# Graph network on one core: edge steps of one tile of 128 edges instead of two, with table entries packed several to a loaded word

## The chip, the cores and the metric

The kernel runs on one core of a Trainium2 chip. The metric is the device time in microseconds (us) of one execution, as the median of several; 6682.52 us before the change.

## What is computed

Three graph attention layers over 6250 nodes and 200000 edges (sorted by destination), with 8 heads of 32 channels. For each edge a logit is made from a term of its source, one of its destination and, in the first two layers, one of its own 16 attributes; a softmax runs over the edges of each destination; the sources' rows are summed with these weights. After the third layer comes a feed-forward block.

```python
alpha = a_src[src] + a_dst[dst] + a_edge          # a_edge in the first two layers
alpha = leaky_relu(alpha, 0.2)
m = segment_max(alpha, dst)
ex = exp(alpha - m[dst])
denom = segment_sum(ex, dst)
out = segment_sum(xp[src] * (ex / denom[dst])[:, :, None], dst) + bias
...
out = out + gelu_tanh(layer_norm(out) @ ffn_w1 + ffn_b1) @ ffn_w2 + ffn_b2   # third layer
```

## The kernel before

**Tiles, steps, groups.** The sorted edges are cut into tiles of 128 edges, the nodes into 49 windows of 128. A step is a run of J tiles that belongs to one window; where a window begins within a step, that step stands twice, once for each window. G = 16 tiles make a group (a "macro" M in the code), so with J = 2 a group is S = 8 steps. 200000 edges are 782 steps of 256; 49 more for the windows' borders make 831, rounded up to a multiple of 8: STEPS = 832, T = 1664 tiles, MACROS = 104 groups in each of the three layers.

**The table.** `start` works out on the chip which window a step belongs to and writes it to row 0 of the table `m["of"]` (row 32 holds the step's first block of edges). The matmuls of `step_tables` make its entries as sums over the windows. In the edge loop each engine that needs a window loads table entries into registers (`windows_of`, two entries at a load) and works out an address from them.

**One group in the edge loop (`edges`).** GpSimd (POOL) gathers the rows of the 16 x 128 sources from DRAM with one indirect DMA a tile (L857) into one of three slots of `gbuf`; it may reuse a slot when the sums of three groups before are done. ScalarE (ACT) makes the one-hot matrices of edges against nodes (L872 to L891) and the exponentials. VectorE (DVE) and TensorE (PE) pass group M+1 to and fro while they work off group M:

- PE `logits` (L1071): 48 small products (16 tiles x 3 bf16 parts of `a_dst`, L1085), each with a right-hand side at an address worked out from the tile's window, at the end of a group and two groups ahead. The last one sets `pre_ready`.
- DVE `add_sources` (L1318, L1323): waits for `pre_ready` and for the group's gathers, makes `alpha`.
- PE `turn_logits` (L1104), DVE `tile_maxima` (two scans and `tails`), PE `move_ends` (L1108), DVE `carries`, PE `move_carries` (L1112, L1113), DVE `maxima` (L1355 to L1359, gives `mx`), PE `turn_maxima` (L1117), DVE `differences`, ACT `exponentials`.
- DVE `weigh` (L1293): the gathered rows times the exponentials, a quarter of a group at a time.
- PE `sums` (L1098): for each step one-hot times rows, J matmuls (of two passes each) added up in one PSUM bank. There are BANKS = 4 such banks (3 in the third layer), so step s has to wait until DVE has added step s - 4 to the result.
- DVE `add` (L1304): adds a step's bank to the rows of its window in `acc`, whose address comes from the table; each add waits for the one before it (`added`).

All engines run from an order written out by hand: `body(M)` on each engine places the sums (PE) and the adds (DVE), through `to(...)`, between the hops named above. PE does the sums of steps 0 and 1 before `turn_logits`, 2 and 3 before `move_ends`, 4 and 5 before `move_carries`, 6 before `turn_maxima`, 7 after it, and then `logits(M + 2)`. 49 times a layer (once for each window, in every second group or so) work on finished nodes is added; in the third layer the feed-forward block is spread over some groups (`ups`, `downs`). SyncE (SP) loads, for each group, the destinations (L760), one piece of the edge attributes a step (L771, first two layers), the links and a small table.

Of the kernel before, what the change touches and what calls it, by code (L numbers as in the profile page):

```python
# [6 lines left out]
I32 = mybir.dt.int32  # L7
# [18 lines left out]
J = 2  # L26
# [15 lines left out]
NO_NODE = 1 << 14  # L42
FF = 4 * F
# [43 lines left out]
def build(nc, A, out):  # L87
    with ExitStack() as ctx:
# [33 lines left out]
        m["of"] = sb("of", [33, STEPS], I32)  # L122
# [32 lines left out]
def start(nc, sem, A, m, d, psum):  # L155
# [14 lines left out]
    with ExitStack() as ctx:  # L170
# [60 lines left out]
        cuts = [(0, min(512, STEPS)), (min(512, STEPS), STEPS)]  # L231

        with nc.Block() as block:
# [123 lines left out]
            def _(dve):  # L357
# [55 lines left out]
                then(V.tensor_scalar(cw[:, :], m["pidx"][0:W, :], float(WINDOWS), None, ALU.subtract))  # L413
                ch.inc(V.tensor_scalar(cb[:, :], cb[:, :], float(PAD_BLOCK), None, ALU.subtract))
# [12 lines left out]
                for c, (a, b) in enumerate(cuts):  # L427
                    ch.inc(V.tensor_scalar(m["of"][0:1, a:b], psum[0:1, 5 + c, 0:b - a], float(WINDOWS), None, ALU.add))
                    ch.inc(V.tensor_scalar(m["of"][32:33, a:b], psum[32:33, 5 + c, 0:b - a], float(PAD_BLOCK), None,
                                           ALU.add))  # L430
# [106 lines left out]
            def _(pe):  # L537
# [33 lines left out]
                def step_tables():  # L571
                    for c, (a, b) in enumerate(cuts):
# [53 lines left out]
def edges(nc, sem, A, m, d, psum, l, out=None):  # L626
# [37 lines left out]
    with ExitStack() as ctx:  # L664
# [88 lines left out]
        with nc.Block() as block:  # L753
            @block.sync
            def _(sp):
                def load_macro(M):
# [6 lines left out]
                    if has_ea:  # L763
                        _, at = nc.values_load_multi_w_load_instructions(
                            m["of"][32:33, M * S:(M + 1) * S], engines=[ENG.SP], min_val=0, max_val=PAD_BLOCK)
# [513 lines left out]
            def _(dve):  # L1279
# [32 lines left out]

                def add_sources(M, between=None):
# [12 lines left out]
                def tile_maxima(M):  # L1326
# [3 lines left out]
                    ch.inc(V.tensor_tensor_scan(fwd, link[:, b, 0:P], psT, -BIG, ALU.add, ALU.max))  # L1330
# [166 lines left out]
                def body(M, ns, w):  # L1497
# [34 lines left out]
                    if more:  # L1532
                        add_sources(M + 1, lambda: to(1))
# [80 lines left out]
```

## Time and profile before

| | before |
|---|---|
| median of 3 runs | 6682.52 us (6682.09 to 6682.77) |
| profiled execution, its own time | 6674.01 us |
| its span | 6672.3 us |
| granted TensorE clock, mean | 0.824 |
| PE busy | 5200.3 us (78%) |
| DVE busy | 4348.2 us (65%) |
| ACT busy | 4155.3 us (62%) |
| POOL busy | 4769.5 us (71%) |
| POOL: gathers L857 | 4992 |
| PE: products L1085 | 14976 |
| DVE: adds L1304 | 2496 |

The span runs from the first to the last instruction of the profiled execution; what its own time has over it, 1.7 us, lies outside. An engine's busy share is a mean over the start, three edge loops and the gaps between them. Instructions that an engine's queue handles alone (loads into registers, register arithmetic, semaphores) are not in it; the trace shows them as PEldq, DVEq or SPq.

### The profile page before, as it was taken

How to read it: one execution, taken by the hardware profiler on the slowest of the kernel's cores; microseconds unless marked ns; L12 is line 12 of the kernel's file. 1: busy time of each engine (PE TensorE's matmuls, PEld its weight loads, DVE VectorE, ACT ScalarE, POOL GpSimd, SP SyncE). 2: the span in 40 equal slices, each digit the busy share in tenths (PEclk: the TensorE clock that was granted, in tenths of full speed). 3: DMA queues.
4: the chain of work that ended last, by engine and by line, in shares of the span. 5: the costliest groups of instructions: out<-in, count | busy, mean ns of one | idle time of the engine just before them, and what ended most of it. 6: DMA issues, size and time to landing. Idle time of an engine off the chain costs nothing. (4 is left out here: it accounts for less than half of the span.)

```text
span 6672.3 us, 133172 instructions
## 1 busy us (share of the span) xinstructions
PE 5200.3 (78%) x31689; PEld 3849.0 (58%) x31689; DVE 4348.2 (65%) x11815; ACT 4155.3 (62%) x8236; POOL 4769.5 (71%) x5032
## 2 busy tenths in 40 slices
PE   5677777777777578888878878768888888888887
PEld 4555555555555456555555555545666666666665
DVE  3566666666666466676666666656666777676665
ACT  3555555555555466666666666646666766666675
POOL 2777777777777577777777777757777777777773
PEclk8788888888888788887888888877888888888888
DMA  8555555555555455555555555545555555555453
GB/s 175 146 151 148 147 147 151 147 148 151 148 150 149 115 152 161 152 158 159 157 160 157 158 158 154 161 124 141 141 145 143 147 144 142 144 143 146 138 149 83
DMA packets 514259, 982.41 MB, mean 147 GB/s; under 512 B 133351, under 2 KB 313105, under 8 KB 513534
## 3 DMA queue, kind: packets, MB, share of 16 engines
q0 software_dynamic: 240336, 676.91, 37.8%
q1 hardware_dynamic: 266398, 290.22, 14.4%
q10 hardware_dynamic: 6800, 6.76, 0.4%
q8 instruction: 314, 5.14, 0.3%
q14 instruction: 411, 3.37, 0.2%
HBM read 926.23 MB, written 47.15 MB: 146 GB/s over the span
## 5 line engine op out<-in xcount | busy, mean ns | idle before, releaser
L857 POOL DMA_INDIRECT gbuf_e<-htab,src_t x4992 | 4747.9, 951 | 1778.9 <-issue 1500.4
L1098 PE MATMUL psum<-gbuf_e,onehot_e 128*128 128x264 f32 (+1 forms) x9984 | 3150.8, 463 | 84.3 <-DVE gbuf_e L1293 83.3
L1098 PEld LDWEIGHTS psum<-gbuf_e,onehot_e 128*128 128x128 f32 x9984 | 2175.1, 229 | 543.9 <-issue 92.4
L1293 DVE TENSOR_TENSOR gbuf_e<-gbuf_e,psum 128x1024 f32<-128x1024 f32 x1248 | 1495.4, 1216 | 222.5 <-ACT psum L897 204.8
L872 ACT ACTIVATE onehot_e<-iota,nd_t 128x128 f32<-128x128 f32 x4992 | 1496.2, 388 | 49.0 <-PE psum L1098 48.5
L1304 DVE TENSOR_TENSOR acc<-acc,psum 128x264 f32 (+1 forms) x2496 | 1064.5, 426 | 658.4 <-PE psum L1098 586.5
L1085 PE MATMUL psum<-a_dst,onehot_t_e 128*128 x14976 | 790.8, 170 | 82.8 <-issue 55.1
L1085 PEld LDWEIGHTS psum<-a_dst,onehot_t_e 128*128 128x128 bf16 x14976 | 701.6, 100 | 214.3 <-issue 111.0
L1104 PE MATMUL psum<-ident,alpha_e 128*128 128x128 f32 x312 | 126.5, 405 | 895.1 <-DVE alpha_e L1323 895.0
L887 ACT ACTIVATE onehot_t_e<-dl_e,pidx 128x2048 bf16<-128x2048 bf16 x312 | 621.5, 1992 | 255.3 <-DMA dl_e<-nd_dram 255.3
L897 ACT ACTIVATE psum<-dif_e 128x128 f32<-128x128 f32 x312 | 87.4, 280 | 1060.1 <-DVE dif_e L1368 1014.2
L1104 PEld LDWEIGHTS psum<-ident,alpha_e 128*128 128x128 f32 x312 | 52.9, 169 | 1035.0 <-DVE alpha_e L1323 1030.7
L1318 DVE TENSOR_TENSOR alpha_e<-psum,gbuf_e 128x128 f32<-128x128 f32 x312 | 116.2, 372 | 796.1 <-DMA gbuf_e<-htab,src_t 795.7
L878 ACT ACTIVATE onehot_e<-onehot_e 128x2048 f32<-128x2048 f32 x312 | 595.9, 1910 | 9.9
L891 ACT ACTIVATE onehot_t_e<-onehot_t_e 128x2048 bf16<-128x2048 bf16 x312 | 595.7, 1909 | 9.2
L945 ACT ACTIVATE row_e<-psum 128x264 f32<-128x264 f32 x98 | 38.3, 391 | 398.0 <-PE psum L1133 397.9
L1117 PE MATMUL psum<-ident,mx_e 128*128 128x128 f32 x312 | 104.2, 334 | 182.9 <-DVE mx_e L1359 181.6
L1171 PE MATMUL psum<-o_t_e,w_e 128*128 128x256 f32 (+1 forms) x800 | 229.7, 438 | 7.0 <-ACT g_e L1002 6.4
L1117 PEld LDWEIGHTS psum<-ident,mx_e 128*128 128x128 f32 x312 | 44.3, 142 | 302.0 <-DVE mx_e L1359 298.1
L1081 PE MATMUL psum<-webd,ea_e 128*128 128x64 f32 x832 | 163.5, 280 | 61.5 <-ACT onehot_t_e L891 37.4
L1189 PE MATMUL psum<-w_e,g_e 128*128 128x256 f32 x784 | 193.9, 392 | 0.0
L1133 PE MATMUL psum<-wx,h_t_e 128*128 128x272 f32 x392 | 188.7, 631 | 0.7 <-ACT h_t_e L929 0.7
(250 smaller groups left out, 4812.2 us busy)
## 6 DMA issues: line engine op xcount, KB each, us to landing
dl_e<-nd_dram SPq DMA_DIRECT2D x312, 512.0 KB
gbuf_e<-htab,src_t POOLq DMA_INDIRECT x4992
ea_e<-in_ea_b SPq DMA_DIRECT2D x1664, 16.0 KB
link_e<-link_dram SPq DMA_DIRECT2D x312, 64.5 KB
htab<-row_e SPq DMA_DIRECT2D x98, 132.0 KB
link_dram<-link SPq DMA_DIRECT2D x13, 516.0 KB, 18.1
htab<-row_s ACTq DMA_DIRECT2D x25, 264.0 KB
own_row_e<-htab SPq DMA_DIRECT2D x49, 132.0 KB
```

The lines of the kernel that those rows point to most:

```text
L857: pool.indirect_dma_start(out=gbuf[:, M % SLOTS, t, 0:ROW], out_offset=None, in_=d["htab"][l], in_offset=bass.IndirectOffsetOnAxis(ap=m["s ...
L872: last = X.activation(onehot[:, M % 2, t, :], m["iota"][:, :], ACT.Abs, bias=m["nd_t"][:, at:at + 1])
L878: X.activation(onehot[:, M % 2, :, :], onehot[:, M % 2, :, :], ACT.Relu, bias=1.0, scale=-1.0).then_inc(onehot_ready, 1)
L887: n = ch.inc(X.activation(onehot_t[:, b, :, :], dl[:, :, :], ACT.Abs, bias=m["pidx"][:, 0:1]))
L891: X.activation(onehot_t[:, b, :, :], onehot_t[:, b, :, :], ACT.Relu, bias=1.0, scale=-1.0).then_inc(onehot_t_ready, 1)
L1085: last = X.matmul(psA[:, t * H:(t + 1) * H], onehot_t[:, b, t, :], a3[:, bass.ds(w[t // J], 1), q, :].rearrange("p o h -> p (o h)"), start ...
L1098: last = X.matmul(psM[:, step % banks, 0:W], onehot[:, M % 2, t + j, :], gbuf[:, M % SLOTS, t + j, :], start=j == 0, stop=j == J - 1)
L1133: last = X.matmul(psN[:, 0:ROW + H], h_t[:, k, :], m["wx"][l + 1][:, k, :], start=k == 0 and l == 0, stop=k == KT - 1)
L1171: last = X.matmul(psum[:, pair_bank[c % 2], 0:n], w1[:, kk, c * P:(c + 1) * P], o_t[:, kk, 0:n], start=kk == 0, stop=kk == KT - 1)
L1189: last = X.matmul(psum[:, pair_bank[b], 0:F], g[:, c, b * P:(b + 1) * P], w2[:, c, :], start=False, stop=c == FT - 1)
L1293: V.tensor_tensor(rows, rows, exP[:, t, :].unsqueeze(3).to_broadcast([P, 4, H, C]), ALU.mult).then_inc(weighted, 1)
L1304: V.tensor_tensor(acc_of(w[s]), acc_of(w[s]), psM[:, step % banks, 0:W], ALU.add).then_inc(added, 1)
```

## The change

J goes from 2 to 1, so a step is one tile: 1563 steps of 128 edges and 49 more are 1612, rounded up to a multiple of 16: T = 1616 tiles, MACROS = 101 groups a layer, S = 16 steps in a group. Every step keeps one bank, one add and one piece of edge attributes.

The table gets packed words: four windows of 6 bits in one, or two block numbers of 11 bits. One load brings a word; `unpacked` takes it apart with shifts and masks in registers. `step_tables` writes the packed words by adding matmuls with factors 1, 64, 4096, ... The check of the loaded value is left out. DVE's `body` places the adds one by one between the operations of a hop (`between`, `one`, `two`), and counts in steps, no longer in eighths of a group. PE's `body` is unchanged; its eighths are now two steps.

```diff
-J = 2
+J = 1
...
+W_PACK, W_BITS = 4, 6
+B_PACK, B_BITS = 2, 11
...
+        def unpacked(eng, word, pack, bits, largest):
+            why = "setup packs the table from indices in this range"
+            _, v = nc.values_load_multi_w_load_instructions(
+                word, engines=[eng], min_val=0, max_val=largest * sum(1 << bits * r for r in range(pack)),
+                skip_runtime_bounds_check_because=why)
+            return [nc.s_assert_within((x >> bits * r) & (1 << bits) - 1, min_val=0, max_val=largest,
+                                       skip_runtime_bounds_check_because=why) for x in v for r in range(pack)]
+
         def windows_of(eng, M, q):
 
-            a = M * S + q * (S // 4)
-            _, w = nc.values_load_multi_w_load_instructions(m["of"][0:1, a:a + S // 4], engines=[eng],
-                                                            min_val=0, max_val=WINDOWS)
-            return list(w)
+            at = (M * S + q * (S // 4)) // W_PACK
+            return unpacked(eng, m["of"][0:1, at:at + S // 4 // W_PACK], W_PACK, W_BITS, WINDOWS)
...
                 def step_tables():
-                    for c, (a, b) in enumerate(cuts):
-                        M.matmul(psum[0:1, 5 + c, 0:b - a], cw[:, :], inn[:, a * J:b * J:J])
-                        last = M.matmul(psum[32:33, 5 + c, 0:b - a], ones[0:W, 0:1], inb[:, a * J:b * J:J])
+                    for r in range(W_PACK):
+                        M.matmul(psum[0:1, 5, 0:T // W_PACK], cwr[:, r:r + 1], inn[:, r:T:W_PACK], start=r == 0,
+                                 stop=r == W_PACK - 1)
...
-                def tile_maxima(M):
+                def tile_maxima(M, between=nothing):
...
                     ch.inc(V.tensor_tensor_scan(fwd, link[:, b, 0:P], psT, -BIG, ALU.add, ALU.max))
+                    between()
...
                     if more:
                         add_sources(M + 1, lambda: to(1))
+                    to(2)
                     quarter(2)
-                    to(2)
+                    to(3)
                     if more:
-                        tile_maxima(M + 1)
-                    to(3)
+                        tile_maxima(M + 1, lambda: to(4))
+                    to(5)
                     quarter(3)
-                    to(4)
+                    to(6)
                     if more:
-                        carries(M + 1)
+                        carries(M + 1, lambda: to(7))
...
-                    to(5)
+                    to(9)
                     if more:
-                        maxima(M + 1)
-                    to(6)
+                        maxima(M + 1, lambda: to(10), lambda: to(11))
+                    to(12)
...
-                    to(7)
+                    to(13)
                     if more:
-                        differences(M + 1)
+                        differences(M + 1, lambda: to(14))
+                    to(15)
```

What the built programs hold, at the three places that matter. On POOL, the gathers of one layer, before:

```order
L857 DMA gbuf_e<-htab,src_t 128x264 x1664
```

and with the change:

```order
L880 DMA gbuf_e<-htab,src_t 128x264 x1616
```

That is 48 gathers, three groups, fewer in each layer.

On PE, in `logits` of the first layer, two tiles of a group (`ISA` is a computation in registers, here of the address of the right-hand side), before:

```order
L1085 ISA
L1085 MATMUL psum<-a_dst_0,onehot_t_e 128x8
L1085 ISA
L1085 MATMUL psum<-a_dst_0,onehot_t_e 128x8
L1085 ISA
L1085 MATMUL psum<-a_dst_0,onehot_t_e 128x8 x4
```

and with the change:

```order
L1108 REGISTER_ALU x2
L1108 ISA
L1108 MATMUL psum<-a_dst_0,onehot_t_e 128x8
L1108 ISA
L1108 MATMUL psum<-a_dst_0,onehot_t_e 128x8
L1108 ISA
L1108 MATMUL psum<-a_dst_0,onehot_t_e 128x8
L1108 REGISTER_ALU x2
L1108 ISA
L1108 MATMUL psum<-a_dst_0,onehot_t_e 128x8
L1108 ISA
L1108 MATMUL psum<-a_dst_0,onehot_t_e 128x8
```

(the second tile's third product follows). The second tile no longer shares the first one's addresses: 6 address computations for two tiles instead of 3, so 48 in a group instead of 24, and 7 register instructions for every four tiles (the first of four needs one, the others two) that take the word apart.

On DVE, from the weighing of the third quarter to the tails of `tile_maxima`, before:

```order
L1293 TENSOR_TENSOR gbuf_e<-gbuf_e,psum 128x32x32
L743 TENSOR_LOAD of
L743 ISA x4
L1304 ISA
L1304 TENSOR_TENSOR acc<-acc,psum 128x264
L1330 SCALAR_TENSOR_TENSOR local_e<-link_e,psum 128x128
L1331 SCALAR_TENSOR_TENSOR local_e<-link_e,psum 128x128
L1332 TENSOR_TENSOR tails_e<-block,local_e 128x2x16
```

and with the change:

```order
L1316 TENSOR_TENSOR gbuf_e<-gbuf_e,psum 128x32x32
L759 TENSOR_LOAD of
L1327 REGISTER_ALU x2
L1327 ISA
L1327 TENSOR_TENSOR acc<-acc,psum 128x264
L1356 SCALAR_TENSOR_TENSOR local_e<-link_e,psum 128x128
L1327 REGISTER_ALU x2
L1327 ISA
L1327 TENSOR_TENSOR acc<-acc,psum 128x264
L1358 SCALAR_TENSOR_TENSOR local_e<-link_e,psum 128x128
L1359 TENSOR_TENSOR tails_e<-block,local_e 128x2x16
```

One more add now stands between the two scans, each add has up to two more register instructions ahead of it, and the four register instructions behind each load are gone.

## Rows read from the trace of the kernel before

**Rows 1.** The page: span, then each engine's busy time, share and instructions.
```profile
span 6672.3 us, 133172 instructions
PE 5200.3 (78%) x31689; PEld 3849.0 (58%) x31689; DVE 4348.2 (65%) x11815; ACT 4155.3 (62%) x8236; POOL 4769.5 (71%) x5032
```

**Rows 2.** Instructions of line L857: ns min/median/max, first and last start.
```profile
L857 POOL DMA_INDIRECT gbuf_e<-htab,src_t x4992: 940/946/1252, 147.6 to 6592.2; - x200
```

**Rows 3.** Timeline of POOL in the first layer: start us, us, what, [idle before].
```profile
2000.21 0.94 POOL L857 DMA_INDIRECT gbuf_e<-htab,src_t  x1 [0.30 <-issue]
2001.46 0.95 POOL L857 DMA_INDIRECT gbuf_e<-htab,src_t  x1 [0.30 <-issue]
```

**Rows 4.** Instructions of L1318, one a group, in layers one, two and three.
```profile
L1318 DVE TENSOR_TENSOR alpha_e<-psum,gbuf_e x104: 375/379/385, 169.3 to 2236.8; 128x128 f32<-128x128 f32 x104
...
L1318 DVE TENSOR_TENSOR alpha_e<-psum,gbuf_e x104: 375/379/385, 2292.7 to 4366.3; 128x128 f32<-128x128 f32 x104
...
L1318 DVE TENSOR_TENSOR alpha_e<-psum,gbuf_e x104: 347/359/375, 4431.7 to 6601.3; 128x128 f32<-128x128 f32 x104
```

**Rows 5.** Waits of PE for alpha in layers one, two, three; POOL's for PE in three.
```profile
PE psum L1104 <- DVE alpha_e L1323: 513.8, 104, 7.6
...
PE psum L1104 <- DVE alpha_e L1323: 290.6, 99, 11.1
...
PE psum L1104 <- DVE alpha_e L1323: 90.7, 46, 13.3
...
POOL gbuf_e L857 <- PE psum L1098: 96.6, 42, 5.5
```

**Rows 6.** Timeline of PE over one group of the first layer.
```profile
2035.42 0.47 PE L1104 MATMUL psum<-ident,alpha_e 128*128 128x128 f32 x1 [3.89 <-DVE alpha_e L1323]
2035.69 3.51 PE L1098 MATMUL psum<-gbuf_e,onehot_e 128*128 128x264 f32 x8
...
2039.28 2.05 PE L1098 MATMUL psum<-gbuf_e,onehot_e 128*128 128x264 f32 x8
...
2043.41 0.33 PE L1117 MATMUL psum<-ident,mx_e 128*128 128x128 f32 x1 [0.28 <-issue]
...
2047.22 2.02 PE L1098 MATMUL psum<-gbuf_e,onehot_e 128*128 128x264 f32 x8
```

**Rows 7.** Instructions of L1085; PEldq is what PE's queue handles alone.
```profile
L1085 PE MATMUL psum<-a_dst,onehot_t_e x14976: 166/167/214, 159.5 to 6598.2; 128*128 x200
L1085 PEldq FUSED_REGOPS  x7488: 46/46/51, 159.0 to 6598.0; - x198
```

**Rows 8.** Chain of waits in the third layer: start us, us, what.
```profile
5769.33 3.30 PE psum L1085 x48
```

**Rows 9.** Timeline of PE, the same 48 products behind a backlog of other matmuls.
```profile
5246.99 2.17 PE L1085 MATMUL psum<-a_dst,onehot_t_e 128*128 x48
```

**Rows 10.** Timeline of DVE in the group of rows 6.
```profile
2036.41 0.43 DVE L1304 TENSOR_TENSOR acc<-acc,psum 128x264 f32 x1
2036.75 0.42 DVE L1330 TENSOR_TENSOR_SCAN local_e<-link_e,psum 128x128 f32<-128x128 f32 x1
...
2041.91 0.19 DVE L1355 TENSOR_TENSOR picked_e<-psum,block 128x32 f32<-128x32 f32 x1 [0.88 <-PE psum L1113]
...
2043.27 0.41 DVE L1304 TENSOR_TENSOR acc<-acc,psum 128x264 f32 x1
2043.89 0.43 DVE L1304 TENSOR_TENSOR acc<-acc,psum 128x264 f32 x1 [0.21 <-DVE acc L1304]
```

**Rows 11.** Instructions of L743 on DVE's queue and of L771 on SP's.
```profile
L743 DVEq TENSOR_LOAD <-of x1248: 518/529/962, 176.1 to 6604.7; - x179
...
L771 SPq DMA_DIRECT2D ea_e<-in_ea_b x1664: 315/316/1985, 150.3 to 4342.2; - x185
```

**Rows 12.** Windows in rows 6: us, PE, PEld, DVE, ACT, POOL busy, granted clock, DMA share, GB/s.
```profile
2035.70:2039.10 3.40, 3.40 (x9) 2.35 (x8) 3.26 (x7) 2.01 (x2) 2.48 (x4) 0.54 0.59 135
2039.30:2041.20 1.90, 1.90 (x10) 1.42 (x8) 1.65 (x8) 0.00 (x0) 1.59 (x2) 1.00 0.88 310
```

More of the change, by code:

```diff
@@ L42 @@
 NO_NODE = 1 << 14
+W_PACK, W_BITS = 4, 6
+B_PACK, B_BITS = 2, 11
+assert WINDOWS < 1 << W_BITS and NB <= 1 << B_BITS
+W_ONES = sum(1 << W_BITS * r for r in range(W_PACK))
+B_ONES = sum(1 << B_BITS * r for r in range(B_PACK))
 FF = 4 * F
@@ L230, in start @@
         psI = psum[:, 4, :]
-        cuts = [(0, min(512, STEPS)), (min(512, STEPS), STEPS)]
+        cwr = sb("cwr", [W, W_PACK])
+        onr = sb("onr", [W, B_PACK])
+        half = T // B_PACK // 2
         with nc.Block() as block:
@@ L426, in _ @@
                 dve.wait_ge(ps_done, 3)
-                for c, (a, b) in enumerate(cuts):
-                    ch.inc(V.tensor_scalar(m["of"][0:1, a:b], psum[0:1, 5 + c, 0:b - a], float(WINDOWS), None, ALU.add))
-                    ch.inc(V.tensor_scalar(m["of"][32:33, a:b], psum[32:33, 5 + c, 0:b - a], float(PAD_BLOCK), None,
-                                           ALU.add))
+                ch.inc(V.tensor_scalar(m["of"][0:1, 0:T // W_PACK], psum[0:1, 5, 0:T // W_PACK],
+                                       float(WINDOWS * W_ONES), None, ALU.add))
+                for c in range(2):
+                    ch.inc(V.tensor_scalar(m["of"][32:33, c * half:(c + 1) * half], psum[32:33, 6 + c, 0:half],
+                                           float(PAD_BLOCK * B_ONES), None, ALU.add))
                 ch.wait(dve)
@@ L571, in step_tables @@
                 def step_tables():
-                    for c, (a, b) in enumerate(cuts):
-                        M.matmul(psum[0:1, 5 + c, 0:b - a], cw[:, :], inn[:, a * J:b * J:J])
-                        last = M.matmul(psum[32:33, 5 + c, 0:b - a], ones[0:W, 0:1], inb[:, a * J:b * J:J])
+                    for r in range(W_PACK):
+                        M.matmul(psum[0:1, 5, 0:T // W_PACK], cwr[:, r:r + 1], inn[:, r:T:W_PACK], start=r == 0,
+                                 stop=r == W_PACK - 1)
+                    for c in range(2):
+                        for r in range(B_PACK):
+                            last = M.matmul(psum[32:33, 6 + c, 0:half], onr[:, r:r + 1],
+                                            inb[:, c * half * B_PACK + r:(c + 1) * half * B_PACK:B_PACK], start=r == 0,
+                                            stop=r == B_PACK - 1)
                     last.then_inc(ps_done, 1)
@@ L1334, in tile_maxima, with carries @@
                                     .to_broadcast([P, 2, G]), ALU.mult).then_inc(ends_ready, 1)
-                def carries(M):
+                def carries(M, between=nothing):
                     b = M % 2
@@ L1350, in carries, with maxima @@
                                     ALU.mult, ALU.mult).then_inc(carry_ready, 1)
-                def maxima(M):
+                def maxima(M, one=nothing, two=nothing):
                     b = M % 2
@@ L1356, in maxima, with differences @@
                                          block16.unsqueeze(1).to_broadcast([P, 2, G]), ALU.mult))
-                    then(V.reduce_sum(cin[:, :], picked[:, :, :], axis=AX.X))
-                    then(V.tensor_tensor_scan(fwd, link[:, b, 0:P], psT, cin[:, 0:1], ALU.add, ALU.max))
+                    n = ch.inc(V.reduce_sum(cin[:, :], picked[:, :, :], axis=AX.X))
+                    one()
+                    ch.wait(dve, n)
+                    n = ch.inc(V.tensor_tensor_scan(fwd, link[:, b, 0:P], psT, cin[:, 0:1], ALU.add, ALU.max))
+                    two()
+                    ch.wait(dve, n)
                     V.tensor_tensor_scan(mx[:, ::-1], link[:, b, P:0:-1], fwd[:, ::-1], cin[:, 1:2], ALU.add, ALU.max
                                          ).then_inc(max_ready, 1)
-                def differences(M):
+                def differences(M, between=nothing):
                     b = M % 2
@@ L1558, in body @@
                             last_sums(i)
-                    to(8)
+                    to(16)
                     if M == 0 and l == 2:
```

19 lines of the change are left out of this document (13 added, 6 removed).

## The prediction

> **What bounds the kernel now.** I began with the page's busy shares: no engine is over 78% [rows 1]. Such a share is a mean over stages, so I looked for a stream without holes instead. POOL's line of gathers is one: 4992 gathers of 946 ns [rows 2], and in the timeline each starts 1.25 us after the one before, 0.95 of work and 0.30 of issue [rows 3]. Sixteen of them make a group, 20.0 us.
>
> Next, the pace of the groups by layer. L1318 runs once a group; from its first to its last start, over 103 intervals, a group takes (2236.8 - 169.3) / 103 = 20.07 us in the first layer, 20.13 in the second and 21.06 in the third [rows 4]. So the first two layers go at POOL's pace and the third is slower than that. The three add up to 61.26 us; 104 of each are 6371 us, and 301 of the span's 6672 us are start, gaps between layers and end, which the change hardly touches.
>
> Last, how much room the loop of PE and DVE has under that pace. PE waits for `alpha`, which waits for the gathers: 513.8, 290.6 and 90.7 us in the three layers [rows 5], or 4.94, 2.79 and 0.87 us a group. Without them a group would take 15.1, 17.3 and 20.2 us. I call this the loop's own time. In the third layer POOL waits for PE's sums (96.6 us [rows 5]): there the loop already sets the pace.
>
> **What the change takes away.** 9 of 312 groups go, with all that belongs to them. At 61.26 us for three this is 184 us, 2.8%, if the groups keep their pace. That holds only as long as the loop's own time, plus what the change adds to it (x us a group), stays below the gathers. The old span is reached at 20.07 + (17.3 + x) + (20.2 + x) = (6672 - 301) / 101 = 63.1, so x = 2.8 us. The whole question is whether x is under or over 2.8.
>
> **What it adds, one: addresses in PE's queue.** `logits` now computes an address for each of 48 products; before, the second tile of a step used those of the first, and the trace has 7488 computations for 14976 products, 24 a group, 46 ns each by themselves [rows 7]. They cost more than 46 ns. In the chain the 48 products hold PE for 3.30 us [rows 8]; behind a backlog of other matmuls, while the queue could compute ahead, they take 2.17 [rows 9]. So without backlog the computations set the pace: 3.30 / 24 = 0.1375 us each, with the two products between them. Twenty-four more are 3.3 us. To these come 28 register instructions that unpack windows. The trace has none like them on PE; at least they cost the 0.046 of a computation, at most the full 0.1375, so 1.3 to 3.9 us. I take 0.09, the middle, as nothing has to be sent to the array behind them: 2.5 us. Together 5.8 us. A part is hidden where a backlog stands; 3.30 and 2.17 differ by 1.1 us [rows 8, 9], and I take off half, 0.6, since `logits` comes right after the sums of the last tile, whose wait on an add keeps the queue from running ahead. **5.2 us** a group, between 3.5 (4.6 less 1.1) and 7.2.
>
> Who waits behind it: `pre_ready`, and with it DVE's `add_sources`, and on PE itself the first four tiles' sums of the next group and `turn_logits`. After `mx` (2043.41) the old group needed 3.8 us until the next group's sums began (2047.22) [rows 6]. This stretch lies wholly on the loop.
>
> **Two: adds on DVE.** A group has 16 adds of 0.43 us instead of 8. From `alpha` to `mx` the old loop has 4 of them, the new one 10. An add followed by something independent costs 0.34 (2036.41 to 2036.75), one that follows an add costs 0.62 (2043.27 to 2043.89, with 0.21 of idle time) [rows 10], and to this come two register instructions, say 0.09 each: 0.80. Six more cost 2.0 to 4.8 us. Against that, DVE waited 0.88 in this stretch for PE's carries [rows 10], which would be filled, so the lower bound is 1.1. I take **2.0**: the new order puts other work between most of the adds, and the first of them run while PE sums the first four tiles. The other two of the eight new adds stand behind `mx`, beside the longer `logits`, and cost nothing; nor does weighing, which is done before `pre_ready` comes. Were `logits` short, these would show.
>
> Each bank now holds one tile, so PE runs at most four tiles ahead of DVE's adds, not eight, and three instead of six in the third layer. So sums queue behind adds, and `move_ends` and `move_carries` behind those sums. This is in the 2.0, and it is why I don't take less.
>
> **What I cost at nothing.** The loads: one of 0.53 us a quarter as before [rows 11], and the checks behind it are gone; both lie beside weighing. SP: 8 more pieces of attributes a group at 0.32 us each [rows 11] and some register work, about 4 us in a 20 us group, two groups ahead of use; were that lead gone, `logits` would wait for the attributes by up to as much. ACT loses 3% of its work. The larger table matmuls in the setup are four instructions more, beside the projections.
>
> **The sum.** x = 5.2 + 2.0 = 7.2. The first layer gets 15.1 + 7.2 = 22.3, the second 17.3 + 7.2 = 24.5. In the third, PE's feed-forward matmuls fill some of the time in which it would wait for adds, so I take 6.0: 26.2. Sum 73.0; 101 times that and 301 is 7674 us of span. The profiled run's own time is 1.7 us over its span, and the median of the runs (6682.5) 8.5 over that, so I add 10: **7684 us**, 15% slower. POOL is then no bound in any layer.
>
> **Rivals.**
> *A: the computations stay hidden, POOL keeps the pace, faster.* It decides if x stays under 2.8. For it: the queue can compute ahead [rows 9], and the first layer alone has 4.94 us of room. Against it: the second and third layers have 2.8 and 0.9, and two additions would both have to vanish there. Time: 301 + 101 x 61.26 + 10 = 6498 us.
> *B: two thirds of the computations hide behind sums, DVE's chain is what is left.* Behind a backlog 1.1 us hid [rows 9]; with backlog in every group 3.9 of the 5.8 might. Then x = 1.9 + 2.0 = 3.9: 20.07 + 21.2 + 24.1 = 65.4, so 6916 us. Against it: the waits on `added` stand in the same queue, and there are now sixteen.
> The Trainium skill, "TensorE: Matmul & The Clock Gate", table at its head, gives this engine a queue 64 deep; with a weight load for each product that is 32 of the 48 products, the two thirds of this rival. The trace agrees that the queue runs ahead behind a backlog, and that without one it doesn't [rows 8].
> *C: PE's clock falls.* Eight passes took 3.51 us at a granted clock of 0.54, near the 1.2 GHz level, after a wait of 3.89 us, and 2.05 at 1.00, the 2.4 GHz level [rows 6, 12]. If the sparse products and more waits keep it low, the other three sets of sums grow by 1.46 each, 4.4 us; half of it hides beside DVE's adds: 73.0 + 3 x 2.2 = 79.6, so 8351 us.
> That the change doesn't do what it says is out: the built program holds 1616 gathers a layer instead of 1664.
>
> **Chances.** Forecast 0.62, A 0.10, B 0.15, C 0.10, and 0.03 for something in between that ends near the old time. A measurement of this kernel can tell 0.2%, 13 us, from no change. Faster by more than that 0.10, within it 0.02, slower by more 0.88. The range: 0.10 of A is left out below, which puts the lower end just under B, at 6890. Above, the register instructions at their bound and nothing hidden (7.2 for 5.2) add 2.0 x 303 = 606 us, 8290, and C is a little higher; 8300 leaves out C's upper part, under 0.10.
>
> **What the profile after would show.** Right: intervals of the line of `alpha`'s first add of about 22, 24.5 and 26 us by layer; 48 products in 8 to 9 us where they took 3.3; POOL with long waits for PE's sums in all three layers; PE's waits for `alpha` that name no gather behind them. Wrong: gathers still 1.25 us apart throughout; or products in under 5 us; or DVE's adds apart by much more than 0.8 us with PE waiting for them, which would put the loss on DVE instead.

## The result, and the profile after

The changed kernel takes **8087.66 us** (median of 4 runs, 8079.14 to 8098.93); the one before had 6682.31 beside it. The ratio is 1.2107, with a 95% interval from 1.2086 to 1.2128. The profiled execution took 8079.14 us, its mean granted clock was 0.754.

The page of the changed kernel, span and engines, as in [rows 1]:

```profile
span 8077.4 us, 160501 instructions
...
PE 6700.4 (83%) x30881; PEld 4578.8 (57%) x30881; DVE 5235.5 (65%) x13980; ACT 4109.2 (51%) x8029; POOL 4628.5 (57%) x4888
```

POOL's busy time fell with the three groups a layer that went, and its share fell from 71% to 57%. PE, with 808 matmuls fewer, is busy for 1500 us more.

The first add of `alpha`, one a group, in layers one, two and three (now L1344), answers to [rows 4]:

```profile
L1344 DVE TENSOR_TENSOR alpha_e<-psum,gbuf_e x101: 374/379/386, 182.3 to 2498.8; 128x128 f32<-128x128 f32 x101
...
L1344 DVE TENSOR_TENSOR alpha_e<-psum,gbuf_e x101: 374/378/384, 2565.7 to 5025.8; 128x128 f32<-128x128 f32 x101
...
L1344 DVE TENSOR_TENSOR alpha_e<-psum,gbuf_e x101: 353/365/374, 5105.2 to 7990.8; 128x128 f32<-128x128 f32 x101
```

Over 100 intervals a group takes 23.17, 24.60 and 28.86 us, where it took 20.07, 20.13 and 21.06. The three add up to 76.63 instead of 61.26. No layer goes at the gathers' 20 us any more. The same rows give the rest of the span: start, gaps between layers and end are 182.3 + 66.9 + 79.4 + 86.6 = 415.2, less one period of each layer 338.6. Before it was 301; start, gaps and end each grew by 11 to 16 us.

Waits in the windows of layers one, two and three (us in total, times, longest), to be read beside [rows 5]:

```profile
POOL gbuf_e L880 <- PE psum L1121: 311.3, 98, 4.5
PE psum L1121 <- DVE acc L1327: 124.5, 285, 0.9
...
POOL gbuf_e L880 <- PE psum L1121: 427.0, 88, 11.0
PE psum L1121 <- DVE acc L1327: 136.7, 310, 0.9
...
POOL gbuf_e L880 <- PE psum L1121: 860.5, 97, 19.1
PE psum L1121 <- DVE acc L1327: 282.5, 273, 3.8
```

PE's waits for `alpha`, 513.8 us in the first layer before, are gone: 2.7 us in the second layer and 8.2 in the third are all that is left. That is not the sign that the prediction named (waits for `alpha` with no gather behind them): in the changed kernel the sums that stand ahead of `turn_logits` on PE end after `alpha` is there. POOL, which set the pace, now waits for PE's sums in every layer. PE's sums wait for adds.

Timeline of PE over one group of the first layer (start us, us, what, [idle before]), beside [rows 6]:

```profile
2000.68 0.33 PE L1140 MATMUL psum<-ident,mx_e 128*128 128x128 f32 x1 [0.41 <-DVE mx_e L1391]
...
2001.91 1.19 PE L1108 MATMUL psum<-a_dst,onehot_t_e 128*128 x9
2003.28 0.89 PE L1108 MATMUL psum<-a_dst,onehot_t_e 128*128 x6 [0.17 <-issue]
...
2006.04 4.45 PE L1108 MATMUL psum<-a_dst,onehot_t_e 128*128 x24
2010.53 3.86 PE L1121 MATMUL psum<-gbuf_e,onehot_e 128*128 128x264 f32 x8
2014.18 0.42 PE L1127 MATMUL psum<-ident,alpha_e 128*128 128x128 f32 x1
...
2020.28 1.47 PE L1121 MATMUL psum<-gbuf_e,onehot_e 128*128 128x264 f32 x4 [0.35 <-DVE acc L1327]
...
2023.46 0.68 PE L1121 MATMUL psum<-gbuf_e,onehot_e 128*128 128x264 f32 x2 [0.53 <-DVE acc L1327]
2024.56 0.33 PE L1140 MATMUL psum<-ident,mx_e 128*128 128x128 f32 x1 [0.41 <-DVE mx_e L1391]
```

The group falls into three stretches. From `mx` to the next group's sums it is 9.85 us (2000.68 to 2010.53), where [rows 6] have 3.81: that is `logits`, 8.5 us of it. From those sums to `turn_logits` it is 3.65. From `turn_logits` to `mx` it is 10.38 (2014.18 to 2024.56) where [rows 6] have 7.99: sums that wait for adds, and a late `mx`. Those 2.4 us are not all from the change, since this group has a node's projection in that stretch (2.02 us of PE from 2014.40 on) and that of [rows 6] has none.

One group can mislead, so here are the means over all groups of a layer but the first and the last, from the starts of `turn_logits`, of `turn_maxima` (the first thing behind `mx`) and of the first sum behind the products, before and after, in us:

| stretch | layer one | layer two | layer three |
|---|---|---|---|
| `turn_logits` to `mx` | 8.87, 9.72 | 9.13, 10.63 | 9.93, 13.61 |
| `mx` to the next group's sums | 3.86, 9.90 | 5.68, 10.52 | 7.36, 12.07 |
| these sums to `turn_logits` | 7.34, 3.60 | 5.32, 3.52 | 3.80, 3.30 |
| of that, PE's idle time ahead of `turn_logits` | 4.92, 0 | 2.72, 0 | 0.75, 0 |

So what came in at `logits` is 6.0, 4.8 and 4.7 us a group, what came in at the exchange with DVE 0.9, 1.5 and 3.7, and at the sums ahead of `turn_logits` 1.2, 0.9 and 0.3 once the old waits for `alpha` are left out.

Two windows of that timeline, the products and the four tiles' sums behind them (us; PE, PEld, DVE, ACT, POOL busy; granted clock; DMA share; GB/s), beside [rows 12]:

```profile
2001.91:2010.40 8.49, 6.71 (x53) 4.75 (x51) 3.99 (x8) 7.93 (x22) 5.91 (x7) 0.76 0.37 103
2010.60:2014.10 3.50, 3.50 (x8) 2.65 (x9) 2.16 (x5) 0.00 (x0) 2.59 (x4) 0.50 0.46 121
```

The eight passes behind the products take 3.50 us at a granted clock of 0.50, the 1.2 GHz level. The same eight took 2.02 before, at 2047.22 in [rows 6]. PE did not idle ahead of them; it did 8.49 us of small products with gaps. `turn_logits` stands behind them on PE, though `alpha` is there at 2012.4; in the mean of the three layers it stands ready for 1.7, 1.6 and 1.5 us. The low clock is there all over the first two layers: the mean granted clock in these sums is 0.50 and 0.51, where it was 0.87 and 0.82, and from the first of the eight passes to the last it takes 3.20 and 3.18 us instead of 1.98 and 2.16. In the third layer it is 0.59 for 0.67, and 2.93 us for 2.66.

What PE's queue handles in `logits` (L1108) and the loads (L759), beside [rows 7] and [rows 11]:

```profile
L1108 PEldq FUSED_REGOPS  x14544: 46/46/46, 173.0 to 7990.4; - x200
...
L1108 PEldq ALU_OP  x8484: 32/36/42, 172.9 to 7990.1; - x198
...
L759 PEldq TENSOR_LOAD <-of x1212: 295/301/713, 152.3 to 7979.8; - x174
```

That is 48 computations of an address and 28 register instructions a group. A load of one word takes 0.30 us, where one of two words took 0.53.

### The profile page after: what moved, and what is told of

Read it like the earlier page. It is cut to its first block and busy times, and to the rows that moved or that the text cites. A ratio compares the mean times of both kernels' runs of the same rounds, so it can differ in the third digit from the quotient of the medians.

```text
span 8077.4 us, 160501 instructions
## 1 busy us (share of the span) xinstructions
PE 6700.4 (83%) x30881; PEld 4578.8 (57%) x30881; DVE 5235.5 (65%) x13980; ACT 4109.2 (51%) x8029; POOL 4628.5 (57%) x4888
## 5 line engine op out<-in xcount | busy, mean ns | idle before, releaser
L880 POOL DMA_INDIRECT gbuf_e<-htab,src_t x4848 | 4606.8, 950 | 3297.1 <-PE psum L1121 1598.8
L1121 PE MATMUL psum<-gbuf_e,onehot_e 128*128 128x264 f32 (+1 forms) x9696 | 3557.5, 498 | 614.1 <-DVE acc L1327 543.8
L1121 PEld LDWEIGHTS psum<-gbuf_e,onehot_e 128*128 128x128 f32 x9696 | 2120.1, 241 | 1557.9 <-issue 992.9
L1327 DVE TENSOR_TENSOR acc<-acc,psum 128x264 f32 (+1 forms) x4848 | 2089.2, 431 | 1288.6 <-PE psum L1121 883.9
L1108 PE MATMUL psum<-a_dst,onehot_t_e 128*128 x14544 | 1882.7, 181 | 513.8 <-issue 167.5
L1108 PEld LDWEIGHTS psum<-a_dst,onehot_t_e 128*128 128x128 bf16 x14544 | 1378.1, 104 | 1071.7 <-issue 769.4
L1344 DVE TENSOR_TENSOR alpha_e<-psum,gbuf_e 128x128 f32<-128x128 f32 x303 | 113.3, 374 | 729.1 <-issue 381.2
L1383 DVE TENSOR_TENSOR picked_e<-psum,block 128x32 f32<-128x32 f32 x303 | 58.0, 191 | 333.2 <-PE psum L1136 329.1
L1194 PEld LDWEIGHTS psum<-o_t_e,w_e 128*128 128x128 f32 x800 | 191.3, 254 | 49.2 <-ACT g_e L1025 9.6
L1104 PEld LDWEIGHTS psum<-webd,ea_e 128*128 128x128 f32 x808 | 170.2, 242 | 72.1 <-ACT onehot_t_e L914 37.1
L1025 ACT ACTIVATE g_e<-psum,fb1n_e 128x256 f32<-128x256 f32 (+1 forms) x200 | 90.8, 466 | 209.4 <-PE psum L1194 208.8
```

The costliest lines, as they stand in the source:

```text
L880: pool.indirect_dma_start(out=gbuf[:, M % SLOTS, t, 0:ROW], out_offset=None, in_=d["htab"][l], in_offset=bass.IndirectOffsetOnAxis(ap=m["s ...
L1104: X.matmul(psA[:, c:c + G // 2 * H], ea[:, b, half, :], m["webd"][:, l, :, :].rearrange("p t h -> p (t h)"), start=True, stop=False)
L1108: last = X.matmul(psA[:, t * H:(t + 1) * H], onehot_t[:, b, t, :], a3[:, bass.ds(w[t // J], 1), q, :].rearrange("p o h -> p (o h)"), start ...
L1121: last = X.matmul(psM[:, step % banks, 0:W], onehot[:, M % 2, t + j, :], gbuf[:, M % SLOTS, t + j, :], start=j == 0, stop=j == J - 1)
L1194: last = X.matmul(psum[:, pair_bank[c % 2], 0:n], w1[:, kk, c * P:(c + 1) * P], o_t[:, kk, 0:n], start=kk == 0, stop=kk == KT - 1)
L1327: V.tensor_tensor(acc_of(w[s]), acc_of(w[s]), psM[:, step % banks, 0:W], ALU.add).then_inc(added, 1)
```

## Experiments

I call the mean time from the first to the last product's start in a group's `logits` the **products' stretch**. It was 2.31, 2.51 and 2.62 us in the three layers before and is 8.31, 7.22 and 7.86 now. Periods are worked out as above, from the source line of `alpha`. Except for the last experiment each kernel had one execution, beside one of the kernel before or more on the same chip (6671.77 to 6685.37). The kernel before alone varies by 14 us over these chips, so a smaller difference between two single executions says nothing.

The theory was that of the prediction: addresses in PE's queue are the larger part, DVE's adds with the shorter lead the smaller. The rivals were that the adds are the larger part, or that either vanishes beside the other.

### The addresses, taken away and added

**The changed kernel with a fixed window in `logits`.** This leaves out all 48 computations, the 28 register instructions and the table loads on PE.

```diff
-    a3[:, bass.ds(w[t // J], 1), q, :].rearrange("p o h -> p (o h)"),
+    a3[:, 0:1, q, :].rearrange("p o h -> p (o h)"),
```

> The changed kernel, with the right-hand sides of the logits' products at the fixed window 0, so that PE computes no address for them (the logits are those of window 0). Everything on DVE stays: 16 adds a group with their addresses, one tile a bank. Theory (PE's queue of address computations is the larger part): the 48 products fall from 8 to 9 us to about 2 to 3, the groups of the three layers from 23.2, 24.6 and 28.9 us to 20.1 (the gathers' pace), 20.1 to 20.5 and 23 to 24; about 6700 us, between 6600 and 6850. Rival (DVE's adds and the single-tile banks make the loss): at most 1 us a group is won, over 7700 us.

Measured 7015.59 us (6673.31 before on that chip). The source line of `alpha` in the three layers:

```profile
L1349 DVE SCALAR_TENSOR_TENSOR alpha_e<-alpha_e x101: 279/285/343, 172.7 to 2179.6; 128x128 f32<-128x128 f32 x101
...
L1349 DVE SCALAR_TENSOR_TENSOR alpha_e<-alpha_e x101: 278/284/293, 2243.3 to 4362.5; 128x128 f32<-128x128 f32 x101
...
L1349 DVE SCALAR_TENSOR_TENSOR alpha_e<-alpha_e x101: 275/284/343, 4441.8 to 6921.5; 128x128 f32<-128x128 f32 x101
```

Periods 20.07, 21.19 and 24.80. The first layer is back at the gathers' pace. The addresses are worth 8087.7 - 7015.6 = 1072 us against a loss of 1405. The 1072 hold the 24 computations that the kernel before has too: the products' stretch is 0.8, 1.0 and 1.4 us shorter than it was there, at full price 101 x 3.2, some 330 us. That leaves over 740 us for the change, still the larger part, and the rival fell. But the time is above my range too: 342 us over the kernel before are left, with no address computed in `logits` at all. The loop is 21.19 - 17.3 = 3.9 us a group over its old own time in the second layer and 24.80 - 20.2 = 4.6 in the third. This is more than the 2.0 of the prediction, but it is not the same thing. With `logits` short, PE's sums come to wait for the weighing, which the prediction expected for that case. The waits in the three layers:

```profile
PE psum L1121 <- DVE gbuf_e L1316: 232.6, 100, 3.8
...
PE psum L1121 <- DVE gbuf_e L1316: 112.4, 88, 2.1
...
PE psum L1121 <- DVE gbuf_e L1316: 141.6, 54, 4.8
```

The changed kernel has one such wait a layer, of 3.6, 3.4 and 5.6 us. The products' stretch is 1.2 to 1.5 us and the mean clock is back at 0.822.

**The kernel before with an address for each tile.** Each tile's window is masked out of its step's word first, so that every tile needs its own three computations (16 register instructions a group, not 28).

```diff
+    at = nc.s_assert_within((w[t // J] >> 6 * (t % J)) + (w[t // J] & 63) * (t % J), min_val=0, max_val=WINDOWS,
+                            skip_runtime_bounds_check_because="a window is under 64")
...
-    a3[:, bass.ds(w[t // J], 1), q, :].rearrange("p o h -> p (o h)"),
+    a3[:, bass.ds(at, 1), q, :].rearrange("p o h -> p (o h)"),
```

> The kernel before (steps of two tiles, 8 adds, 104 groups), with only one thing of the change: PE computes an address for each product of each tile and takes the window apart with register instructions, with the same values. Theory: x is about 5.4 us a group without any add: 20.5, 22.7 and 25.4 us a group, so 104 x 68.6 + 301 = 7435 us, between 7150 and 7650. Rival (DVE's adds make the loss): the products hide behind the gathers, at most 6800 us.

Measured 7083.81 us, 410 more than before. The queue's work in `logits`:

```profile
L1088 PEldq FUSED_REGOPS  x14976: 46/46/59, 156.8 to 7006.0; - x200
...
L1088 PEldq ALU_OP  x4992: 36/36/47, 157.2 to 7005.6; - x200
```

and `alpha` in the second and third layers:

```profile
L1326 DVE SCALAR_TENSOR_TENSOR alpha_e<-alpha_e x104: 282/285/306, 2285.9 to 4475.0; 128x128 f32<-128x128 f32 x104
...
L1326 DVE SCALAR_TENSOR_TENSOR alpha_e<-alpha_e x104: 272/284/346, 4542.3 to 7008.9; 128x128 f32<-128x128 f32 x104
```

Periods 20.05, 21.25 and 23.95; products' stretch 7.03, 6.56 and 6.74. So the stretch grew by 4.1 to 4.7 us and the loop by 21.25 - 17.3 = 4.0 and 23.95 - 20.2 = 3.8; the first layer hid all of it in its 4.94 us of room. The rival, that the additions vanish, fell. The result is below the theory's range, since the stretch grew by less than the 5.4 us that the expectation took: this kernel has 16 register instructions where the changed one has 28. So the additional addresses cost 410 us when they come first, into a loop with room; what they cost in a full one is tested below.

The rows of PE's queue give the prices, alike in both kernels: behind a computation the queue's next instruction starts 0.124 us later (median), with the product in between, and behind a register instruction 0.097 us later. 48 of the one and 28 of the other are 8.7 us, about what `logits` took in the group of the timeline. By the stretches, 12 register instructions more (28 for 16) are 1.28, 0.66 and 1.12 us in the three layers, 0.06 to 0.11 each.

**The kernel before with a fixed window.** The same edit as in the first experiment, on the kernel before.

> The kernel before, with the logits' products at the fixed window 0, so none of PE's 24 address computations a group is left. Theory: the first two layers stand at the gathers' pace and gain nothing; the third, whose loop sets its pace (20.2 us by itself), comes near the gathers' 20.1: about 104 x 60.3 + 301 = 6570 us, 1.6% faster. Rival (the third layer is held by the feed-forward work alone): 6670 us, no change.

Measured 6646.67 us, 27 less than before; periods 20.06, 20.13 and 20.81. Two layers are held by the gathers, and only the third gains, 0.25 us a group. So half as many computations, in a loop with room, were worth 27 us, a figure not far above the scatter of single runs.

### DVE's side

**The changed kernel with every add to one fixed place** (a spare window): no address and no register work ahead of the adds on DVE, one table load a group instead of four, the same 16 adds.

```diff
-    V.tensor_tensor(acc_of(w[s]), acc_of(w[s]), psM[:, step % banks, 0:W], ALU.add).then_inc(added, 1)
+    V.tensor_tensor(acc_at, acc_at, psM[:, step % banks, 0:W], ALU.add).then_inc(added, 1)
```

> The changed kernel, with all of DVE's adds going to one fixed spare window, so that the 16 adds stay and their register instructions go (the sums land in no node). Theory: the register instructions cost DVE about 0.2 us an add, ten of them lie between alpha and mx, some beside waits for PE: 1 to 1.5 us a group, so 7650 to 7800 us against 8088. Rival (register work on DVE is the larger part of the loss): under 7300 us.

Measured 7710.39 us, 377 less than the changed kernel, as the theory had it; periods 22.12, 23.86 and 27.26, that is 1.0, 0.7 and 1.6 us a group less. So part of DVE's price is not the adds but what stands ahead of them in its queue. The timeline of DVE in the changed kernel, to be read beside [rows 10], shows where:

```profile
2001.31 0.43 DVE L1327 TENSOR_TENSOR acc<-acc,psum 128x264 f32 x1 [0.28 <-DVE acc L1327]
...
2002.89 0.43 DVE L1327 TENSOR_TENSOR acc<-acc,psum 128x264 f32 x1 [0.29 <-issue]
2003.68 0.43 DVE L1327 TENSOR_TENSOR acc<-acc,psum 128x264 f32 x1 [0.36 <-DVE acc L1327]
```

Two adds behind each other start 0.79 us apart, where it was 0.62.

**The kernel before with each bank added twice**, first to the spare window and then to its own: 16 adds a group, with two tiles to a bank and the full lead.

```diff
+    then(V.tensor_tensor(spare, spare, psM[:, step % banks, 0:W], ALU.add))
```

> The kernel before, in which DVE adds each bank twice: once to a spare window that no node uses, then, after a wait for it, to its own. So 16 adds a group as in the changed kernel, with the old lead of eight tiles, the old places of the adds and the old addresses on PE. Theory (both number and lead count): the first layer stays at 20.1 us a group, the second goes to 20.5, the third to 22.5 to 23.5; 6850 to 7000 us. Rival (the number of adds alone is the 3.4 to 4.9 us a group that the changed kernel has over the one with tile-wise addresses): 21.0 and 24.5 us in layers two and three, 7100 us or more.

Measured 6891.38 us (6671.77 before), 220 more, as expected; periods 20.04, 20.95 and 22.18. In the second layer that is 20.95 - 17.3 = 3.7 us, in the third 22.18 - 20.2 = 2.0. The 3.7 is too high by what DVE still waits for gathers in that layer, 59.1 us or 0.6 a group. In the first layer it waits 209.9 us for them, so the loop there is at about 18.0, 2.9 over its old own time.

### The lead of the sums over the adds

**The kernel before with two banks**, so that PE runs four tiles ahead of the adds as in the changed kernel.

```diff
-    banks = BANKS if l < 2 else BANKS - 1
+    banks = 2
```

> The kernel before with two banks for the sums instead of four (three in the third layer). A bank still holds two tiles, so PE may run four tiles ahead of the adds, as in the changed kernel; the number of adds is the old one. Theory (the short lead is a good part of what the adds' side costs): the first layer has room and stays at 20.1 us a group, the second goes to 20.5, the third to 22 or more: 6750 to 6950 us. Rival (only the number of adds counts): under 6700 us.

Measured 6681.28 us (6671.77): 10 us, which can't be told from nothing. My expectation for the theory was wrong.

**The changed kernel with three banks in every layer**, a lead of three tiles where it was four.

```diff
-    banks = BANKS if l < 2 else BANKS - 1
+    banks = BANKS - 1
```

> The changed kernel with three banks in all layers instead of four in the first two; three is what the third layer has. Theory (a lead of three tiles makes PE wait for adds, and that is why the third layer came out 2.7 us a group over the forecast): the first two layers lose about 1 us a group, so 8088 + 202 = 8290 us, between 8180 and 8400. Rival (the third layer's excess is from the feed-forward block's and the nodes' own work on DVE): under 8130 us.

Measured 8382.32 us, 295 more than the changed kernel, as the theory had it; periods 25.14, 25.79 and 28.82, so 2.0 and 1.2 us a group in the two layers where the number changed. A shorter lead costs little or nothing in a loop that has room and a good deal in one that has none. The next three tested that.

**Double adds and two banks together**, on the kernel before:

> The kernel before with both of the last two edits that touch DVE's side: each bank is added twice (16 adds a group), and there are two banks, so PE may run four tiles ahead and not eight. Apart, the second cost 10 us and the first 220. Theory (the short lead costs once DVE has little room): 7050 to 7250 us, the third layer at 23.5 us a group or more. Rival (the lead doesn't matter, the adds alone do): at most 6940 us.

Measured 6923.34 us (6685.37): 238 more than before, against 220 and 10 for the two alone. The theory, that adds and lead make each other dear, fell for this pair, and the rival held: only the adds count here.

**An address for each tile and double adds together:**

> The kernel before with both additions at once: PE's tile-wise addresses and the bank added twice, with the old lead of eight tiles and 104 groups. Alone they cost 410 and 220 us, but each had the loop's room under the gathers to itself. Theory (they lie one behind the other on the loop, so the room is used up once): about 22, 24 and 26.5 us a group, 104 x 72.5 + 301 = 7840 us, between 7600 and 8050, well over 6673 + 630 = 7303. Rival (they overlap, the one fills the other's waits): at most 7303 us.

Measured 7518.09 us (6685.37), 833 more, where the two alone make 410 + 220 = 630. That is under the range of the theory (7600 to 8050) and over the 7303 of the rival: they add up, but less dearly than forecast. On top of the double adds (6891.38) the addresses cost 627 us instead of 410. `alpha` in the three layers:

```profile
L1329 DVE SCALAR_TENSOR_TENSOR alpha_e<-alpha_e x104: 282/284/312, 170.2 to 2329.5; 128x128 f32<-128x128 f32 x104
...
L1329 DVE SCALAR_TENSOR_TENSOR alpha_e<-alpha_e x104: 282/284/340, 2389.6 to 4790.2; 128x128 f32<-128x128 f32 x104
...
L1329 DVE SCALAR_TENSOR_TENSOR alpha_e<-alpha_e x104: 284/284/332, 4863.7 to 7437.3; 128x128 f32<-128x128 f32 x104
```

Periods 20.96, 23.31 and 24.99. Most of the 200 us beyond the sum are room that either edit alone could still use: in the first layer each alone cost nothing, both cost 0.9 us a group; in the second the addresses alone had the first 2.9 us free.

**All three together:**

> The last kernel (tile-wise addresses, each bank added twice) with two banks, a lead of four tiles. The changed kernel's groups still take 2.2, 1.3 and 3.9 us more than that kernel's 21.0, 23.3 and 25.0. Theory (once the loop is full, the lead of PE over the adds is what is left, as three banks instead of four cost the changed kernel 295 us): 22, 24 and 26.5 us or more a group, 7800 us or more. Rival (the lead costs as little as in a loop with room, 10 to 32 us; what is left is the register work ahead of each add, and what a bank with one tile makes of it): at most 7580 us.

Measured 7705.65 us (6672.57), periods 22.10, 23.61 and 25.41. The lead that cost 10 us by itself costs 7705.7 - 7518.1 = 188 here. It came out between what the theory and the rival expected. What DVE's register work was worth above, 1.0 and 0.7 us in the first two layers, brings these periods to 23.1 and 24.3; the changed kernel has 23.17 and 24.60. So there the four parts make up nearly the whole loss.

### Fewer, wider products

If the number of addresses is what costs, one product of 24 columns for each tile, with its three bf16 parts side by side, needs 16 addresses instead of 48. DVE adds up the three parts ahead of its wait for the gathers. The part of the attributes goes into the first 8 of the 24 columns.

```diff
-    for q in range(3):
-        last = X.matmul(psA[:, t * H:(t + 1) * H], onehot_t[:, b, t, :],
-                        a3[:, bass.ds(w[t // J], 1), q, :].rearrange("p o h -> p (o h)"), ...
+    last = X.matmul(psA[:, t, :, :].rearrange("p q h -> p (q h)"), onehot_t[:, b, t, :],
+                    a3[:, bass.ds(w[t // J], 1), :, :].rearrange("p o q h -> p (o q h)"), ...
...
+    r = ch.inc(V.reduce_sum(th, psA.rearrange("p t q h -> p t h q"), axis=AX.X))
```

On the changed kernel:

> The changed kernel with one product of 24 columns for the three parts of a_dst of a tile, so 16 products and 16 address computations a group instead of 48 and 48; the 28 register instructions for unpacking stay. DVE sums the three parts first, half a us before it needs the gathers. Theory: the products' stretch falls from about 8 to about 4.5 us, less 0.5 for the sum: 20.1, 21.5 and 25.7 us a group, about 7120 us, between 6950 and 7350. Rival (unpacking, not the addresses, is the larger part on PE): over 7500 us.

Measured 7255.68 us (6672.34), 832 less than the changed kernel; periods 20.36, 22.13 and 26.03, products' stretch 4.01, 3.00 and 3.75. Within the range of the theory. The addresses' price can be bought back by fewer products; DVE's part stays.

On the kernel before:

> The kernel before with the same merging: 16 products and 8 address computations a group instead of 48 and 24. Its first two layers stand at the gathers' pace and can win nothing; in the third, taking all of the computations away brought 0.26 us a group, so this can bring no more than that, less up to 0.5 us for the additional sum: 6650 to 6690 us, 0.4% faster at best. Rival (the products themselves, not their addresses, fill PE in the third layer's feed-forward groups, where two thirds of them now go): 6600 us or less.

Measured 6652.13 us, median of 7 runs (6645.26 to 6658.29), against 6672.34. The ratio is 0.9969, with an interval from 0.9958 to 0.9981. Of the versions that do all the work it is the fastest, by 0.3%, and it keeps steps of two tiles. Products' stretch 0.80, 0.83 and 0.66 us; periods 20.04, 20.18 and 20.85. As in the experiment with a fixed window only the third layer can gain, since the gathers hold the others.

## Why the prediction came out as it did

The sign and the mechanism were right, and the size was 404 us short: 8088 against 7684.

- **Break-even at x = 2.8 us a group.** The periods now add up to 76.63, far over 63.1. The reading by layer, the gathers' pace against the loop's own time, carried over: in the first layer, with the most room, tile-wise addresses and double adds each cost nothing. But the room of the second layer was read too large. It puts all of PE's waits for `alpha`, 290.6 us, down to gathers, and DVE's own waits for them in that layer of the kernel before are fewer:

```profile
DVE alpha_e L1318 <- DMA gbuf_e<-htab,src_t: 202.8, 65, 22.0
```

So the own time of that layer is up to 0.8 us over the 17.3, and prices taken against 17.3 can be that much too high. With double adds the layer lost 0.8 us a group while PE still waited 231.5 us for `alpha`.
- **Term one, addresses on PE, 5.2 us.** Right in size. The products' stretch grew by 6.0, 4.7 and 5.2 us, and the way from `mx` to the sums by 6.0, 4.8 and 4.7. A computation with its product takes 0.124 us (0.1375 taken, with two products), a register instruction 0.097 (0.09 taken).
- **Term two, DVE's adds, 2.0 us.** From `turn_logits` to `mx`, where the prediction put it, the changed kernel has 0.9 and 1.5 us more in the first two layers, so 2.0 was rather too much, and 3.7 in the third, where it was far too little. Part of the low price is a gain that the prediction did not count: the mean granted clock in this stretch went from 0.75 to 0.94 in the first layer and from 0.80 to 0.90 in the second, where the old one came right behind PE's wait for `alpha` ([rows 6, 12] show it at 0.54). The term has at least three parts: the adds, the register work ahead of them (0.7 to 1.6 by the experiment), and the shorter lead, which I had put inside the 2.0 and which costs 188 to 295 us once the loop is full. They don't simply add up, as the double adds alone show. The lone price of an add, 0.80, was right (0.79).
- **The third layer's 6.0 instead of 7.2.** Wrong, and the largest miss: 2.7 of the 3.6 us by which the three periods are over the forecast. Its loop grew by 28.86 - 20.2 = 8.7 us. The feed-forward matmuls were to fill waits. Here is a group of that layer on PE:

```profile
6605.34 2.22 PE L1121 MATMUL psum<-gbuf_e,onehot_e 128*128 128x272 f32 x6 [0.34 <-DVE acc L1327]
...
6609.27 1.50 PE L1121 MATMUL psum<-gbuf_e,onehot_e 128*128 128x272 f32 x4 [1.19 <-DVE acc L1327]
...
6612.82 1.92 PE L1108 MATMUL psum<-a_dst,onehot_t_e 128*128 x15
...
6620.62 0.43 PE L1108 MATMUL psum<-a_dst,onehot_t_e 128*128 x3 [0.16 <-issue]
6621.11 3.65 PE L1194 MATMUL psum<-o_t_e,w_e 128*128 128x256 f32 x8
```

PE waits for adds in one part of the group, and the feed-forward matmuls stand behind the products in another. The order is written out, so nothing moves into the wait. This is one group; by the means the layer lost 4.7 us from `mx` to the sums, as the second did, and 3.7 from `turn_logits` to `mx`, so its excess lies in the exchange with DVE. The kernel without addresses lost 4.4 us there. This layer also has one bank less, a lead of three tiles. Of its 28.9 us, all three edits together on the kernel before give 25.41, and the register work on DVE 1.6 more; the 1.8 that are left fit with the lead of three tiles and with the 12 register instructions that the experiment lacks, but that was not tried there, since no bank is spare.
- **The rest of the span, 301.** It became 339. Worked out in the same way it is 342 in the changed kernel without addresses on PE and 311 in the one without DVE's address work, so most of the growth goes with DVE's part.
- **The sum.** 3.6 us a trio more than forecast (76.6 against 73.0) times 101 is 366, and the rest 38: together the 404.
- **Rival A**, computations hidden, fell: the products' stretch is 7 to 8 us in every layer. **Rival B**, two thirds of them hidden, fell with it. In the trace of the changed kernel the first 4, 11 and 7 products of a group (means of the three layers) start within 0.08 us of the one before, so they were ready when the sums ended; the others stand behind their own computations. The Trainium skill, "TensorE: Matmul & The Clock Gate", table at its head, states a queue 64 deep for this engine; the prediction's estimate from it, 32 products ready, is not what these 4 to 11 show. Sums that wait for adds stand in the same queue; that these keep it from running ahead is my reading, not tested.
- **Rival C**, the clock, came true in part, and elsewhere than it said. The mean went from 0.824 to 0.754. The rival put the loss into the other three sets of sums, and there the clock rose in the first two layers. What fell is the clock in the first four tiles' sums, to 0.50. `turn_logits` stands behind them, so what they take longer, 1.2, 1.0 and 0.3 us a group, is at most 101 x 2.5, about 250 us, and the sum of the prediction had nothing for it. No run held the clock by itself. The kernel without addresses has the mean back at 0.822, but 0.55, 0.76 and 0.69 in these sums, so they are slow there too in the first layer. How much of the 1072 us is the queue and how much the clock stays open within that bound.
- **What I cost at nothing.** Right for the loads, which became shorter, and for SP's pieces, which don't show among the waits that the loop ends on. Wrong for the sums ahead of `turn_logits`, as said under rival C.

## What to carry to other kernels

Before a step is made smaller, count what is paid per step and not per byte: addresses from registers in front of small matmuls, dependent adds, and the lead that a fixed number of banks gives. Work out for each stage how much room the loop has under its bound, since additions are nearly free up to it and dear beyond it, and count as room only waits behind which the bound itself stands; two that are each harmless alone can share the same room. Where products are small and their addresses dynamic, one wide product with the parts side by side is the cheaper form.

## What was unexpected in the hardware

- An address from a register and its small product take PE's queue 0.124 us, though the row of the computation shows 46 ns and the product by itself can follow after 0.025 us (the median step in the first two layers of the kernel before); a register instruction of 36 ns takes 0.097. 48 products take 1.2 to 1.5 us with fixed addresses, 2.3 to 2.6 with 24 computations, 6.6 to 7.0 with 48 and 16 register instructions, 7.2 to 8.3 with 48 and 28.
- A table load of one word takes 0.30 us on PE's and DVE's queues, one of two words 0.53.
- The granted clock fell to 0.50 behind 8.5 us of small products in which PE was busy for 6.71 us. PE had no long idle stretch ahead of it. In the first two layers this is so in the mean of all groups, 0.50 and 0.51.
- A lead of four tiles instead of eight cost 10 us (within the scatter) in a loop with room and 188 in a full one; from four to three it cost 295.
